# Later places in two queues, weight casts in quarters, and output weights by column blocks

**Profile.** One profiled execution on the slowest core, in us unless ns is written; L12 is line 12 of the kernel. 1 busy time (PEld: TensorE's weight loads), 2 busy tenths in 40 slices (PEclk: granted clock), 3 DMA queues, 4 the chain that ended last, 5 costly groups with the idle time before them and its releaser, 6 DMA issues.

```text
span 3868.1 us, 67741 instructions; the slowest of 8 cores (3818.8 to 3868.1 us)
## 1 busy us (share of the span) xinstructions
PE 3425.1 (89%) x24864; PEld 2099.9 (54%) x24864; DVE 1427.5 (37%) x3203; ACT 1489.8 (39%) x2532; POOL 467.1 (12%) x673
## 2 busy tenths in 40 slices
PE   7667788998896887887988899999999999999998
PEld 4334445656553545455566555677744455777543
DVE  1444454454442455443555522111144322111244
ACT  2443455566662445554666432212111222211111
POOL 1131112112111122121122200000000000000000
PEclk9988898999997889998999999999999999999999
DMA  9697776558537986587354420376795200767743
GB/s 174 143 231 157 155 147 145 132 143 144 108 112 132 195 174 173 151 133 148 121 123 124 159 98 33 134 249 233 268 309 217 109 33 33 248 242 263 272 160 132
DMA packets 142755, 624.74 MB, mean 162 GB/s; under 512 B 18400, under 2 KB 22496, under 8 KB 119904
## 3 DMA queue, kind: packets, MB, share of 16 engines
q1 hardware_dynamic: 109056, 423.26, 32.4%
q0 software_dynamic: 15520, 114.30, 21.4%
q10 hardware_dynamic: 17856, 82.85, 5.7%
HBM read 612.99 MB, written 188.75 MB: 207 GB/s over the span
## 4 chain that ended last, share of the span: by engine, by line
PE 71%; DMA 12%; DVE 6%; ACT 5%; issue 4%; POOL 1%; ACTq 0%; DVEq 0%; SPq 0%; POOLq 0%
PE ob L1194 12%; PE sc L1104 11%; PE pr L408 9%; PE pr L497 8%; PE sc L1399 6%; PE sc L601 5%; PE ob L1399 3%; PE pr L1399 3%; PE sc L1245 3%; DMA AR<-wqkv_c 3%; PE ob L631 3%; DMA AR<-xT_r 3%; PE pr L440 2%; ACT AR L378 2%; DMA AR<-mu_t 2%
## 5 line engine op out<-in xcount | busy, mean ns | idle before, releaser
L605 ACT ACTIVATE AR<-sc 128x512 bf16<-128x512 f32 (+1 forms) x1152 | 613.0, 575 | 459.4 <-PE sc L601 433.7
L408 PE MATMUL pr<-AR 128*128 128x512 bf16 x2560 | 666.5, 397 | 77.0 <-DMA AR<-xT_r 20.9
L497 PE MATMUL pr<-AR 128*128 128x512 bf16 x2048 | 531.6, 391 | 41.6 <-DMA AR<-wo 19.7
L601 PE MATMUL sc<-AR 128*128 128x256 bf16 (+1 forms) x2304 | 421.3, 276 | 123.7 <-ACT AR L605 100.3
L1194 PE MATMUL ob<-AR 128*128 128x256 bf16 x4096 | 459.6, 273 | 0.0
L1104 PE MATMUL sc<-AR 128*128 128x512 bf16 x2048 | 452.5, 379 | 0.0
L1194 PEld LDWEIGHTS ob<-AR 128*128 128x128 bf16 x4096 | 399.1, 98 | 54.8
L408 PEld LDWEIGHTS pr<-AR 128*128 128x128 bf16 x2560 | 243.5, 101 | 307.3 <-issue 125.8
L601 PEld LDWEIGHTS sc<-AR 128*128 128x128 bf16 x2304 | 205.3, 101 | 260.1 <-issue 160.9
L615 POOL TENSOR_TENSOR AR<-AR 128x256 bf16<-128x256 bf16 x256 | 187.3, 732 | 1159.4 <-ACT AR L605 1152.1
L1104 PEld LDWEIGHTS sc<-AR 128*128 128x128 bf16 x2048 | 197.6, 98 | 226.7
(11 more groups left out here) (109 smaller groups left out, 4017.9 us busy)
## 6 DMA issues: line engine op xcount, KB each, us to landing
AR<-w_c SPq DMA_DIRECT2D x256, 512.0 KB, 6.5
AR<-wqkv_c SPq DMA_DIRECT2D x160, 512.0 KB, 5.4
w_c<-W_r POOLq DMA_DIRECT2D x32, 2048.0 KB, 23.8
AR<-x SPq DMA_DIRECT2D x32, 1024.0 KB, 5.8
x1sp<-AR ACTq DMA_DIRECT2D x32, 1024.0 KB, 6.4
AR<-b SPq DMA_DIRECT2D x32, 1024.0 KB, 10.1
AR<-x1sp SPq DMA_DIRECT2D x32, 1024.0 KB, 5.1
out<-AR ACTq DMA_DIRECT2D x32, 1024.0 KB, 4.5
```

The lines of the kernel that those rows point to most:

```text
L408: tm = p.pe(lambda e, b=b, c=c, w=w, xt=xt: e.matmul(out=pr[b], lhsT=w[:, c * 128:(c + 1) * 128], rhs=xt[:, c * 512:(c + 1) * 512], start= ...
L497: tm = p.pe(lambda e, b=b, h=h, dg=dg, nt=nt, i=i: e.matmul(out=pr[b], lhsT=oT[i % 2][:, nt, h, :], rhs=wo[h][:, dg * 512:(dg + 1) * 512], ...
L601: tm = p.pe(lambda e, b=b, off=off, n=n, kv=kv, j=j, q=q: e.matmul(out=sA[b][:, off:off + n], lhsT=kT[kv][:, j * 128:(j + 1) * 128], rhs=q ...
L605: ta = p.act(lambda e, b=b, eb=eb, lo=lo, hi=hi: e.activation(out=eb[:, lo:hi], in_=sA[b][:, 0:hi - lo], func=AF.Exp), tm, t_E_pe[h % 2])
```

**Timings so far.**

| what | value |
|---|---|
| median of 3 runs | 3883.47 us (3876.22 to 4361.05) |
| profiled execution: its time | 3869.63 us |
| profiled execution: span, slowest core | 3868.1 us |
| TensorE busy | 3425.1 us (89% of the span) |
| VectorE busy | 1427.5 us (37%) |
| ScalarE busy | 1489.8 us (39%) |
| GpSimd busy | 467.1 us (12%) |
| chain that ended last | TensorE 71%, DMA 12%, VectorE 6%, ScalarE 5% |

**Reference program.**

```python
q, k, v = x @ wq, x @ wk, x @ wv             # T = C = 2048, 16 heads, 4 KV heads, D = 128
q = q * cos + rotate_half(q) * sin           # the rotation; k alike
scores = q @ k.T / sqrt(D)                   # causal
out = 0.5 * (softmax(causal(scores)) @ v + softmax(local(scores)) @ v)   # windows of 256
x = layernorm(x + out @ wo)

x_ln = layernorm(x) * gamma + beta
logits = l2norm(x_ln) * scale @ l2norm(mu)   # 16 experts x 128 slots
slot_in = softmax_over_tokens(logits).T @ x_ln
h = gelu(slot_in @ W1 + b1)                  # per expert, 2048 -> 512
slot_out = h @ W2 + b2                       # per expert, 512 -> 2048
x = layernorm(x + softmax_over_slots(logits) @ slot_out)
```

**Change tried.** Queue places: the rotation's products go from 2 to 6 ticks behind its copies, their sum from 3 to 8; in the layer norm ScalarE's apply goes from 3 to 9, its sum of squares from 49 to 57; the squares of `mu` from 1 to 4. The reload of `y` goes from 58 to 62, and an output item ticks on until that load has been queued. Casts: a cast is a quarter of one weight of one expert (8 for each expert, 128 in all). 88 of them (experts 0 to 10) are spread over windows 2 to 13 in proportion to a weight that grows with the window; the other 40 are queued beside the logits of the first element, three for each block of 128 tokens. Each of the experts 11 to 15 has a semaphore of its own. `wo` is loaded as four column blocks of 512 columns, each of four transfers with a semaphore for the block, and an output item waits for its block alone.

```diff
-            after(2, products)
-            after(3, total)
+            after(6, products)
+            after(8, total)
...
-        t_wo = [None]
+        t_wo = [None] * 4
...
-                    t_wo[0], t_oT[i, h // 2], pr_free[b], inc=h == NH - 1)
+                    t_wo[dg], t_oT[i, h // 2], pr_free[b], inc=h == NH - 1)
...
+            while (i, nt) not in t_yx:
+                tick()
...
-                t_y_free[nt] = [t_xl_st[0], tok["m"]]
 
             def reload():
+                t_y_free[nt] = [t_xl[el, n], tok["m"]]
                 if i < 15:
                     load_y(i + 1, nt)
 
-            for n_, fn in ((1, power), (2, bias), (3, apply), (44, lambda: second(0)),
-                           (46, lambda: second(1)), (49, stats), (52, store), (58, reload)):
+            for n_, fn in ((1, power), (3, bias), (9, apply), (46, lambda: second(0)),
+                           (48, lambda: second(1)), (57, stats), (54, store), (62, reload)):
...
-            after(1, square)
-            after(3, more)
+            after(4, square)
+            after(6, more)
...
+        NPRE = 11
+
         def precast(j):
-            e_ = j // 2
-            src, dst = ((d_w1, d_w1c), (d_w2, d_w2c))[j % 2]
-            t_w12.append(p.dma("gpsimd", "D_pre", dst[e_], src[e_]))
+            e_, k = j // 8, j % 8
+            src, dst = ((d_w1, d_w1c), (d_w2, d_w2c))[k // 4]
+            t_w12[max(e_, NPRE - 1)] = p.dma("gpsimd", f"D_pre{max(e_, NPRE - 1)}",
+                                             dst[e_, k % 4], src[e_, k % 4])
...
-                    if h in (3, 5, 7, 9, 11):
-                        yield ("wo", {3: (12, 14), 5: (8, 10), 7: (0,), 9: (4,), 11: (6,)}[h])
+                    if h in (4, 6, 8, 10):
+                        yield ("wo", h // 2 - 2)
...
-        for j in range(32):
-            pre_at[2 + j * 12 // 32].append(j)
+        load = [0.0 if i < 2 or i > 13 else 28 + 7 * (i % 8) for i in range(16)]
+        for j in range(NPRE * 8):
+            i = next(i for i in range(16) if sum(load[:i + 1]) > (j + 0.5) / (NPRE * 8) * sum(load))
+            pre_at[i].append(j)
...
-                    for h in [x for f in it[1] for x in range(f, 4 if f == 0 else f + 2)]:
-                        t_wo[0] = p.dma("gpsimd", "D_wo", wo[h], d_wo[h * 128:(h + 1) * 128, :],
-                                        t_x0_pe[0] if h >= 12 else [t_w_pe[h], t_w_st[h]])
-                    if 6 in it[1]:
+                    dg = it[1]
+                    for h in (12, 8, 0, 4):
+                        t_wo[dg] = p.dma(
+                            "gpsimd", f"D_wo{dg}",
+                            v(WO + h * 4096, BF16, 8192).rearrange("p (h c) -> p h c", h=4)[
+                                :, :, dg * 512:(dg + 1) * 512],
+                            d_wo[h * 128:(h + 4) * 128, dg * 512:(dg + 1) * 512].rearrange(
+                                "(h p) c -> p h c", p=128),
+                            t_x0_pe[0] if h >= 12 else [[t_w_pe[x], t_w_st[x]]
+                                                        for x in range(h, h + 4)])
+                    if dg == 3:
...
-                if pre and min(fa, fp) >= 0.7 * (1 - len(pre) / len(pre_at[i])):
+                if pre and min(fa, fp) >= 0.9 * (1 - len(pre) / len(pre_at[i])):
...
+                if el == 0:
+                    for j in range(NPRE * 8 + n * 3, min(NE * 8, NPRE * 8 + n * 3 + 3)):
+                        precast(j)
...
-                                 t_w12_all)
+                                 t_w12[max(e_, NPRE - 1)])
```

More of the change, by code:

```diff
@@ L846, in build_program @@
                 tick()
-        t_w12 = []
+        t_w12 = {}
+        NPRE = 11
         def precast(j):
-            e_ = j // 2
-            src, dst = ((d_w1, d_w1c), (d_w2, d_w2c))[j % 2]
-            t_w12.append(p.dma("gpsimd", "D_pre", dst[e_], src[e_]))
+            e_, k = j // 8, j % 8
+            src, dst = ((d_w1, d_w1c), (d_w2, d_w2c))[k // 4]
+            t_w12[max(e_, NPRE - 1)] = p.dma("gpsimd", f"D_pre{max(e_, NPRE - 1)}",
+                                             dst[e_, k % 4], src[e_, k % 4])
         def items_of(i):
@@ L1086, in first_phase_done @@
             return t_a_end
-        t_w12_all = t_w12[-1]
         t_etst = [t_att_end]
```

**Forecast.** TensorE was taken to bound the kernel, least full in attention. Terms of 70 + 20 + 20 + 20 + 8 = 138 us, of which 115 were kept, gave 3883 - 115 = 3768 us, range 3680 to 3855.

**After the run.** New time over old: 0.9664, so faster.

Against the kernel before, the change takes a ratio of 0.9664, with a 95% interval of 0.9621 to 0.9706: 3.4% faster. The two executions that the ratio uses took 3747.82 and 3750.9 us; the profiled one is the first, with a span of 3746.3 us.

A forecast was written before the change was run, and what follows sets the result against it.

The forecast's parts named there:

- So they should cost nothing: Beside the logits: moved casts meet TensorE at 99% with DMA at 29%, so they were to cost 0 us.
- ScalarE's queue: In attention: later layer norm operations remove most of ScalarE's 208.7 us standing; half of TensorE's 141.3 us exponential waits, 70 us.
- VectorE's queue: In attention: VectorE stands 255.6 us before the rotation's product, mostly off the path; a gain of 20 us.
- The output weights: At the first output block: column blocks let it begin on a quarter of them; the 19.7 us wait goes.
- The casts' new places in attention: Window beginning the second element: fewer casts recover half the idle time, 20 us, and 8 us of clock.
- Late rotations and stalled two-buffer copies: Strongest way to slower: rotated heads, cast weights late; copies stall TensorE's projections; about 3930 us. Slower by over 2%: 0.06.

**Why the prediction's total held and its terms did not.**

The main cause of the measured 3.4%: the later places in ScalarE's and VectorE's queues. With them alone, and casts and output weights as before, the kernel took 0.9611 of the time before (0.9591 to 0.9631), and TensorE's waits on attention's exponentials fell from 141.3 to 63.2 us. The other half of the change alone made it 0.7% slower (1.0066, 1.0043 to 1.0089).

- The total. The forecast of 3768 us for 3883 us is a ratio of 0.970, within the interval of the measured 0.9664, and the two times that the ratio uses, 3747.82 and 3750.9 us, lie within the range of 3680 to 3855 us; the median of all executions, 3999.01 us, lies above it, and that of the kernel before rose to 4050.02 us. The direction was right. But the size came right by luck, through two errors of opposite sign: attention was to gain 138 us, of which 115 us were kept, and gained 218.4 us, and the logits were to lose nothing and lost 96.7 us.
- "So they should cost nothing", of the casts moved beside the logits, is the step that failed. It was argued from one window of 100 us of the kernel before, TensorE at 99% and DMA at 29%. The runs showed that spare room in the DMA engines is no protection when the transfers wait for nothing: GpSimd issued 15 and 25 casts in two bursts, and behind the second a store that takes 2.7 us without them took 89.0 us, the copy into its single buffer waited 82.35 us for it, and TensorE 68.86 us for the copy; the first burst cost TensorE another 22.0 us in the same way. When each three casts were made to wait for the logits of their block, the first logits stage took 270.6 us in place of 344.1 us, and the kernel 3669.73 us (one time).
- ScalarE's queue, put at 70 us, half of TensorE's 141.3 us of waits on exponentials: the mechanism was right, the size too small. With the later places of the layer norm, of the squares of `mu` and of the reload alone the kernel gained 2.9%, some 112 us of 3870, and the waits on exponentials fell by 80.2 us (to 61.1 us). The rest was not priced as such: TensorE's busy time for the same instructions fell from 3425.1 to 3402.6 us, at a mean granted clock of 0.964 in place of 0.956.
- VectorE's queue, put at 20 us "off the path": too small. The rotation's places alone gained 1.6%, some 62 us, though the waits on exponentials stayed at 127.7 us. More was on the path than the sum allowed: TensorE's waits on VectorE itself fell from 108.1 to 68.9 us, those on the rotation's sum from 20.0 to 1.4 us in their main row. Those on the normalization of the attention blocks, of which the prediction spoke, fell only from 52.7 to 44.9 us.
- The output weights, whose wait of 19.7 us was to go: the column blocks alone gained 0.3% (0.9969), about 12 us, and TensorE still waits 15.5 us for them. That it "goes" was wrong: the first item began 19.6 us earlier (278.43 in place of 298.06 us), and the third and fourth then waited for their own columns.
- The casts' new places in attention, put at 28 us: right in kind, too small. Casts and output weights alone ended attention 78.3 us earlier, and the output weights alone only 5.6 us earlier. On top of the queue places they are worth nearly as much (2075.1 to 2002.0 us); 46.1 of these 73.1 us are TensorE's waits for the projection's weights, 56.7 us with the queue places alone and 10.6 us in the whole change. The 28 us rested on one window of 100 us, the start of the second element. That window did fill: TensorE's busy time in it, 57.6 us before, was 82.83 us with casts and output weights alone, and 62.76 us with the queue places alone.
- Late rotations and stalled two-buffer copies, the way to a slower kernel, did not come in attention: TensorE's waits on the rotation's sum fell, and those on the cast weights went from 4.1 to 3.4 us. The copy that did stall TensorE was one with a single buffer, in the logits.

**What to carry to other kernels.**

In an in-order queue, an operation that must wait should be queued when its operand is due, not when it is first known; the cost of queuing it too early is read from other engines' waits on the work behind it, not from the idle time alone. A transfer that waits for nothing is issued as soon as its queue comes to it, not where the source puts it (here 40 casts in two bursts): tie background transfers to the progress of the stage that they are to accompany. Before calling a stage safe because its engines have room, look for the one transfer in it that has a single buffer behind it.

**What the runs showed of the hardware.**

Forty casts of 1 MB of f32 to 512 KB of bf16 did not hold up the queue that issues them (25 in 12.07 us), but a store of another queue took up to 89.0 us beside them in place of 2.7 us, whether held up by them or by the loads ahead of it. The Trainium skill, in "DMA: Bandwidth & Descriptors", section "Issuing engines are not separate DMA queues", says that transfers started by different engines run on the same 16 DMA engines and interleave; the trace fits that, with the 89.0 us.

During the stall TensorE's granted clock was at the lower of its two levels, 1.2 GHz, a share of 0.50, as this window of the kernel after shows (engines' busy us, then PEclk, DMA share, GB/s):

```profile
2150.00:2170.00 20.00, 0.00 (x0) 0.00 (x0) 0.00 (x0) 0.00 (x0) 0.00 (x0) 0.50 0.84 99
```

The first 32 matmuls after the stall of 68.86 us took 8.77 us, those after the one of 22.02 us took 9.50 us, and 7.07 us is what 32 of them take elsewhere in the stage: each of these waits was paid for once more at its end.
